# Another order of turns, first-layer units and convolution tiles on TensorE in a convolution tower of six steps

## The edit

UNITS gets another order: (G0, 0) goes ahead of ("L0", 1), and (G1, 1) ahead of ("L0", 4). On TensorE ("L0", 6) opens a step, layer 0's other units move among the tiles, the two turns of G1 have the last two tiles of G3 between them, and the two turns of G3 follow each other behind five tiles of G2, with gram_turn behind both. The high half of (G3, 0) goes from VectorE to ScalarE in the steps. The filler matmuls of step six, 6 of 512 and 6 of 256 columns at two places, become 8 of 384 columns at one. The amount of useful work is the same.

```diff
--- before.py
+++ after.py
@@ -56,16 +56,15 @@
 
 
 
-UNITS = [("L0", 6), ("L0", 7), (G2, 0), (G2, 1), ("L0", 0), ("L0", 1), (G0, 0), ("L0", 2), (G0, 1), ("L0", 3),
-         (G1, 0), ("L0", 4), (G1, 1), ("L0", 5), (G3, 0), (G3, 1)]
+UNITS = [("L0", 6), ("L0", 7), (G2, 0), (G2, 1), ("L0", 0), (G0, 0), ("L0", 1), ("L0", 2),
+         (G0, 1), ("L0", 3), (G1, 0), (G1, 1), ("L0", 4), ("L0", 5), (G3, 0), (G3, 1)]
 BEHIND = [1] * 4 + [0] * 12
 UNIT = {kind: u for u, kind in enumerate(UNITS)}
 BANK = [0, 1, 2, 0, 1, 2, 0, 1, 2, 0, 1, 2, 0, 1, 2, 1]
 STAGE = [u % 4 for u in range(16)]
 
 
-VECTOR_CASTS = [[], [UNIT[G2, 1]], [], [], [UNIT[G3, 0]]]
-VECTOR_HIGH = [u for place in VECTOR_CASTS for u in place]
+VECTOR_HIGH = [UNIT[G2, 1]]
 
 
 TILES = {G0: [(1, t) for t in range(8)], G1: [(1, t) for t in range(8, 16)],
@@ -79,7 +78,7 @@
 PIECE = 3
 
 
-STEP_FILL = {(1, "z"): 6, (STEPS, (4, 4)): 6, (STEPS, (6, 2)): 6}
+STEP_FILL = {(1, "z"): 6, (STEPS, (5, 3)): 8}
 
 FILL = {"projection": 4, "layer 3 norm": 5, "layer 3 gelu": 4, "layer 4 norm": 12, "layer 4 gelu": 9, "layer 5 norm": 11, "layer 5 gelu": 6,
         "layer 6 norm": 10, "token norm": 9, "layer 6 gelu": 3, "last norm": 9, "experts norm": 6, "experts input": 3}
@@ -662,22 +661,10 @@
                     keep_busy(count, Y[1][:, first:first + tiles, :].rearrange("p t c -> p (t c)"), tiles)
 
             def step(n):
-                if n == 1:
-                    conv(G0, n, 2, 2)
-                else:
-                    conv(G0, n, 0, 4)
-                if n == 1:
-                    layer0(6, n)
-                    conv(G0, n, 4, 2)
-                    layer0(7, n)
-                    conv(G0, n, 6, 2)
-                else:
-                    layer0(6, n)
-                    if active(G0, n):
-                        conv(G0, n, 4, 3)
-                    layer0(7, n)
-                    if active(G0, n):
-                        conv(G0, n, 7, 1)
+                layer0(6, n)
+                conv(G0, n, 0 if n > 1 else 2, 4 if n > 1 else 2)
+                layer0(7, n)
+                conv(G0, n, 4, 4)
                 turn(G2, 0, n)
                 if active(G1, n):
                     conv(G1, n, 0, 1)
@@ -686,39 +673,40 @@
                     conv(G1, n, 1, 2)
                 layer0(0, n)
                 if active(G1, n):
-                    conv(G1, n, 3, 3)
+                    conv(G1, n, 3, 2)
+                turn(G0, 0, n)
                 layer0(1, n)
-                turn(G0, 0, n)
                 if active(G1, n):
-                    conv(G1, n, 6, 2)
+                    conv(G1, n, 5, 2)
                 layer0(2, n)
+                if active(G1, n):
+                    conv(G1, n, 7, 1)
                 if active(G3, n):
-                    conv(G3, n, 0, 4)
+                    conv(G3, n, 0, 2)
                 turn(G0, 1, n)
+                layer0(3, n)
                 if active(G3, n):
-                    conv(G3, n, 4, 1)
-                layer0(3, n)
+                    conv(G3, n, 2, 2)
                 keep_busy_before("z", n)
                 if n <= GRAM_LAST:
                     gram_z(n)
                 if active(G3, n):
+                    conv(G3, n, 4, 1)
+                turn(G1, 0, n)
+                if active(G3, n):
                     conv(G3, n, 5, 2)
-                turn(G1, 0, n)
+                turn(G1, 1, n)
                 layer0(4, n)
-                turn(G1, 1, n)
                 layer0(5, n)
                 if active(G2, n):
-                    conv(G2, n, 0, 4)
+                    conv(G2, n, 0, 5)
                 turn(G3, 0, n)
-                if active(G2, n):
-                    keep_busy_before((4, 4), n)
-                    conv(G2, n, 4, 2)
+                turn(G3, 1, n)
                 if 0 < n <= GRAM_LAST:
                     gram_turn(n)
-                turn(G3, 1, n)
                 if active(G2, n):
-                    keep_busy_before((6, 2), n)
-                    conv(G2, n, 6, 2)
+                    keep_busy_before((5, 3), n)
+                    conv(G2, n, 5, 3)
 
             layer0(0, 0)
             layer0(1, 0)
@@ -937,11 +925,6 @@
                 high_half(dve, u, n)
                 low_half(dve, u, n)
 
-            def cast(place, n):
-                for u in VECTOR_CASTS[place]:
-                    if unit_active(u, n - BEHIND[u]):
-                        high_half(dve, u, n)
-
             def centre_mean(taps):
 
                 chained(nc.vector.reduce_sum(Wsum[:, taps], W[:, taps, :], AX.X))
@@ -978,16 +961,15 @@
             def step(n):
                 if active(G2, n - 1):
                     norm(G2, n - 1, begun=True)
-                cast(0, n)
                 if active(G0, n):
                     norm(G0, n)
                 if n == 2:
                     dve.wait_ge(w_high, 1)
                     nc.vector.tensor_tensor(WL[:, rest, :], W[:, rest, :], WH[:, rest, :], ALU.subtract).then_inc(weights_ready, 1)
-                cast(1, n)
+                if unit_active(UNIT[(G2, 1)], n - BEHIND[UNIT[(G2, 1)]]):
+                    high_half(dve, UNIT[(G2, 1)], n)
                 if active(G1, n):
                     norm(G1, n)
-                cast(2, n)
                 if n <= GRAM_LAST:
                     gram_q(n)
                 if n == 1:
@@ -1000,7 +982,6 @@
                 elif n <= GRAM_LAST:
                     gram_rsqrt(n)
                     early_split(*EARLY_SPLITS[2])
-                cast(3, n)
                 if n == JOIN_STEP:
                     for _ in join:
                         pass
@@ -1008,7 +989,6 @@
                     first_statistics(G2, n)
                 if n <= GRAM_LAST:
                     gram_scale(n)
-                cast(4, n)
 
             def centre_projection():
```

## The computation

```python
# layer l of 7: taps 10, 3, 3, 3, 3, 2, 2; strides 5, 2, 2, 2, 2, 2, 2; 128 channels
for w, g, b, s in zip(conv_ws, ln_gs, ln_bs, strides):
    h = _conv1d(h, w, s)
    h = jnp.swapaxes(h, -2, -1)
    h = _fp32_layernorm(h, g, b)          # over the 128 channels
    h = jnp.swapaxes(h, -2, -1)
    h = jax.nn.gelu(h, approximate=False)
h = jnp.swapaxes(h, 1, 2)
out = _fp32_layernorm(h, fln_g, fln_b) @ proj_w + proj_b
# then one attention block and one block of experts on these tokens
h = h + attn(_layernorm(h));  h = h + ffn(_layernorm(h))
```

## Where the time went without the edit

| what | value |
| --- | --- |
| median of 3 runs | 254.69 us (254.68 to 255.06) |
| the profiled execution | 254.9 us, span 253.1 us |
| TensorE matmul (PE) busy | 227.3 us, 90% of the span |
| VectorE (DVE) busy | 202.3 us, 80% |
| ScalarE (ACT) busy | 163.8 us, 65% |
| GpSimd (POOL) busy | 141.4 us, 56% |

### One profiled run, no edit

How to read it: one execution, slowest core, us unless ns; L and a number is a source line. 1 busy time by engine, 2 the same in 40 slices (tenths; PEclk the granted TensorE clock), 3 DMA queues, 4 the chain that set the end, 5 groups by cost and what they waited for, 6 DMA issues and landing times. The chain is left out here.

```text
span 253.1 us, 7020 instructions; the slowest of 8 cores (252.5 to 253.1 us)
## 1 busy us (share of the span) xinstructions
PE 227.3 (90%) x2644; PEld 179.3 (71%) x2644; DVE 202.3 (80%) x677; ACT 163.8 (65%) x309; POOL 141.4 (56%) x166
## 2 busy tenths in 40 slices
PE   4988988998999999999979989899998896979994
PEld 1738767977898899899969987555445673846763
DVE  0689899988888798889857998967568968868975
ACT  2147793899299868958995563757275697655440
POOL 3525698569578949776895844393870050003341
PEclk9999999999999999999999999999999999599999
DMA  6711510240033013002600000000000000000001
GB/s 137 208 32 63 159 33 17 55 132 23 21 101 100 0 36 104 4 14 60 185 1 3 5 3 0 3 1 0 0 3 0 0 4 1 4 0 3 0 3 47
DMA packets 8394, 9.88 MB, mean 39 GB/s; under 512 B 1981, under 2 KB 7048, under 8 KB 8360
## 3 DMA queue, kind: packets, MB, share of 16 engines
q1 hardware_dynamic: 7976, 9.03, 13.0%
q10 hardware_dynamic: 384, 0.40, 0.8%
HBM read 7.78 MB, written 0.29 MB: 32 GB/s over the span
## 5 line engine op out<-in xcount | busy, mean ns | idle before, releaser
L442 POOL TENSOR_TENSOR act<-gelu,act 128x512 f16<-128x512 f32 (+2 forms) x91 | 94.8, 1050 | 42.0 <-ACT act L406 31.2
L603 PE MATMUL Y<-conv_w_high,act 128*128 128x128 f16 x1104 | 103.9, 219 | 3.4 <-POOL act L442 2.9
L603 PE MATMUL Y<-conv_w_low,act 128*128 128x128 f16 x552 | 96.0, 219 | 0.0
L603 PEld LDWEIGHTS Y<-conv_w_high,act 128*128 128x128 f16 x1104 | 87.6, 98 | 6.7 <-POOL act L442 4.5
L1098 ACT ACTIVATE gelu<-E,ident_and_gains,gain_scaled 128x512 f32<-128x512 f32 (+2 forms) x91 | 68.2, 756 | 37.1 <-PE E L647 18.8
L603 PEld LDWEIGHTS Y<-conv_w_low,act 128*128 128x128 f16 x552 | 54.1, 98 | 3.3
L406 ACT ACTIVATE act<-gelu 128x512 f16<-128x512 f32 (+2 forms) x81 | 48.8, 610 | 0.8 <-POOL act L434 0.6
L870 DVE BATCH_NORM_STATS2 stats<-Y 128x6 f32<-128x256 f32 x96 | 36.4, 419 | 6.1 <-PE Y L603 5.7
L625 PE MATMUL E<-ident_and_gains,scaled 128*128 128x128 f32 x186 | 28.9, 277 | 4.4 <-DVE scaled L886 3.8
L886 DVE TENSOR_TENSOR scaled<-Y,rsqrt_g 128x512 f32<-128x512 f32 (+3 forms) x49 | 30.5, 659 | 0.9
L2017 POOL TENSOR_TENSOR hidden_low<-hidden,hidden_high 128x384 f16<-128x384 f32 x9 | 8.4, 932 | 34.4 <-ACT hidden_high L1736 34.4
(11 more groups left out here) (428 smaller groups left out, 428.8 us busy)
## 6 DMA issues: line engine op xcount, KB each, us to landing
windows_stacked<-windows_high_low SPq DMA_DIRECT2D x33, 40.0 KB
raw<-in_w SPq DMA_DIRECT2D x6, 192.0 KB, 2.9
raw<-in_w SPq DMA_DIRECT2D x12, 96.0 KB, 2.7
raw<-in_w SPq DMA_DIRECT2D x3, 288.0 KB, 4.1
windows<-in_windows SPq DMA_DIRECT2D x5, 160.0 KB, 2.9
windows_turned<-in_windows_turned SPq DMA_DIRECT2D x5, 160.0 KB, 2.5
conv_w<-in_wconv SPq DMA_DIRECT2D x1, 640.0 KB, 9.7
conv_w<-in_wconv SPq DMA_DIRECT2D x2, 192.0 KB, 8.7
```

Of the source, the lines that this page charges most:

```text
L442: ins = ops.tensor_tensor(act_cols(layer, 1, col, cols, s), gelu_place(u, n)[:, c:c + cols], act_cols(layer, 0, col, cols, s), ALU.subtract)
L603: last = nc.tensor.matmul(Y[YPAIR[g]][:, n, :], src[:, part, c:c + 255:2], wt_part[:, w + tap, :], start=(k == 0), stop=(k == 3 * taps - 1))
```

## Expected

It took TensorE to bound the full steps; about 0.7 us each in steps two to four, 1.0 in five, about 0.5 in six, nothing in one: 3.6 us, 3.3 kept, giving 251.4 us, between 249.7 and 253.3.

## Timing with the edit

New time over old: 0.9852, so faster.

The changed kernel takes 251.38 us (median of 4 runs, 251.25 to 251.75) against 254.88 us of the kernel before in the same job: ratio 0.9852, 95% interval 0.983 to 0.9873, that is 3.8 us by the ratio, 3.2 to 4.3 us by its interval (the two medians lie 3.5 us apart). The profiled execution has a span of 249.6 us on its slowest core, core 6. Lines of the changed kernel are numbered a little lower (L624 for L625, L602 for L603, L646 for L647, L874 for L886, L403 for L404).

A forecast was written before the change was run, and what follows sets the result against it.

The forecast's parts named there:

- TensorE bounds the full steps, so only its idle time can be won: Full steps, 99 to 122 us: matmuls fill 22.16 of 23 us; an order wins only idle time, 0.84 us in step four.
- The fifth G2 tile ahead of the turn, and gram_z one tile sooner, close the 0.63 us gap: Before the turn of (G3, 0): one more G2 tile gives about 0.6 us; VectorE's scaling ends up to 0.4 us sooner.
- Two tiles between the turns of G1, and (G1, 1) ahead of layer 0's unit 4: Bank of ("L0", 5) gets 0.6 us more; low half of (G1, 1) avoids 1.05 us of GpSimd work ahead of it.
- The cast off VectorE "feeds the norms of G2 and G0": High half of (G3, 0): VectorE loses a 0.43 us cast and 0.19 us wait before those norms; ScalarE has room.
- the sum: Gains over steps one to six added up to 3.6 us, of which 3.3 us was kept.
- new wait at the fifth G2 tile: That tile needs the low half of (G1, 0) earlier than before; 3.3 us kept of 3.6.
- Step five: Fifth step: 0.47 us gap at ("L0", 5) and 0.86 us before the sixth G2 tile; gain put at 1.0 us.
- The way to a slower kernel: Low half of (G1, 0) late every step: about 1 us wait instead of 0.84, later first step, 256 us; slower chance 0.08.
- Step one, which the sum put at nothing: First step, bound by gelus and low halves: no gain claimed.

## Afterwards

### Why the prediction was right, and where its reasons were not

The main cause of the 3.8 us is that the change closed gaps of TensorE in the steps: with the same work steps two to five went from 91.67 to 88.43 us (3.24 us less, with TensorE idle for 2.25 us, not 4.79), and step six up to the tail gave 0.57 us more. Neither the tiles nor the cast does that alone. With all tiles new but the cast back on VectorE 1.3 us of the gain was left; with the cast moved but the old placing of the G3 and G2 tiles 1.0 us; with the cast moved and nothing else, nothing (ratio 1.0011).

**TensorE bounds the full steps, so only its idle time can be won: right.** In 23 us of steps four and five it was busy for 22.16 us with 329 matmuls, and after the change for 22.88 us with 339. The 0.63 us ahead of the turn of (G3, 0) and the 0.21 us at layer 0's unit 5 in step four are gone, as are 0.47 and 0.86 us in step five.

**The fifth G2 tile ahead of the turn, and gram_z one tile sooner, close the 0.63 us gap: right.** From the start of G1's scaling to the start of G3's it was 6.20 us (100.91 to 107.11) and is 5.82 us (99.47 to 105.29), the 0.4 us predicted. With that one G3 tile put back ahead of gram_z it is 6.03 us, a wait of 0.21 us comes back ahead of the turn, and steps two to five take 0.34 us longer. With all the old tiles the whole 0.63 us comes back. So the fifth tile does most of it, and the part of gram_z is seen in the trace alone: the timed intervals of the two kernels overlap.

**Two tiles between the turns of G1, and (G1, 1) ahead of layer 0's unit 4: right.** Unit 5 no longer waits in steps three to five; with the old tiles, which put nothing between those turns, it waits 0.22 and 0.59 us in steps four and five. With the tiles kept and the old order of the two units the seventh G2 tile of step five waits 0.43 us, and steps two to five take 0.86 us longer. (The prediction calls it the sixth tile; it is number 6 counted from 0, the first that reads (G1, 1).)

**The cast off VectorE "feeds the norms of G2 and G0", with no term in the sum: the weakest step.** The sum treated it as a help on the side. It is a condition of the whole. The new order asks for the turn of (G0, 0) one tile and one unit sooner and moves the turn of (G3, 0) one tile later in the step. A cast on VectorE behind gram_scale waits for GpSimd's copy of edge columns, and it then begins 0.75 and 1.27 us after G2's last tile in steps four and five, against 0.53 and 0.55 us in the kernel before. The norms of G2 and G0 stand behind it. With the cast put back TensorE waits 0.41, 0.34 and 0.64 us at the turn of (G0, 0) in steps four to six; steps two to five lose 1.29 us, and step six loses 1.32 us and is then 0.75 us longer than in the kernel before. The price of this part, 2.6 us, was in none of the prediction's terms; the sum held only because it reckoned with a kernel that had the cast moved already.

**Sizes.** By step, on the same core:

| step | predicted | measured |
| --- | --- | --- |
| one | nothing | 0.31 longer |
| two, three, four | 0.7 each | 0.62, 0.61, 0.59 |
| five | 1.0 | 1.42 |
| six | 0.5 | 0.57 |
| new wait at the fifth G2 tile | -0.3 in all | 0.77, 0.36, 0.29 and 0.55 in steps two, three, four and six, in the numbers above |

(Steps two to five are from ("L0", 6), at 44.06, 67.28, 90.02, 113.13, 135.73 before and 41.62, 64.22, 86.35, 108.87, 130.05 after.) The wait at the fifth tile was foreseen but mis-sized: 0.3 us in all were set aside, and it took 2.0 us, most of it in steps two and six. Step five was mis-sized the other way: its 1.33 us of listed waits all went, not 1.0. That 251.4 us came so close to 251.38 us is in part luck: its terms were off by some tenths each, and the errors largely cancel.

**The way to a slower kernel**, a wait of 1 us at the fifth tile in every step, did not come: on core 1 it never passed 0.77 us and is 0.29 us in step four.

**What carries nothing:** with the first half of the step put back (layer 0's unit 6 behind four G0 tiles, unit 1 ahead of the turn of (G0, 0)) steps two to five took 88.51 us against 88.43. Starting unit 6 sooner, where ScalarE had sat idle for 2.32 us behind step four before the change, bought nothing that can be seen.

**Step one, which the sum put at nothing, became 0.3 us longer.** On the cores that keep the full granted clock there, G0's first scaling came 9.08 to 9.17 us after layer 0's unit 4 before and 9.68 to 9.76 us after the change, and ("L0", 7) of step two 0.3 us later than before, set off for the tiles. With the cast moved alone the first of these stretches is nearly as before (9.09 to 9.28 us on the seven cores at full clock); with the old G3 and G2 tiles, or with the old first half of the step, 0.3 to 0.4 us stay. So with the old tiles 1.7 us were won in steps two to six, but 0.31 us went in step one, 0.16 us ahead of it and 0.13 us in the tail, and the span of core 1 fell by 1.1 us, near the 1.0 us (0.5 to 1.4) of the timed runs.

**Open:** which part of the change costs the 0.3 us in step one. Open too is how much of step six's 0.57 us comes from its filler, which has 1,536 columns less: it wasn't changed by itself.

### What to carry to other kernels

When one engine bounds a loop, list its gaps in one steady turn of the loop, with what ends each; that list, and not the engines' busy shares, says what an order can win and about how much. A reordering that closes gaps takes slack from the next engine, so ask of each of its instructions that waits for something else (here a cast that waits for a copy on GpSimd) what now stands behind it, and when that is wanted. Undoing a part and doing it alone are two different experiments: this cast was worth 2.6 us in the new order and nothing in the old.

### What was unexpected of the hardware

In the profiled execution of the changed kernel the granted clock fell right after the start on cores 5, 6 and 7 (0.66, 0.62 and 0.66 from 18 to 21 us) and stayed at 1.00 there on cores 0 to 4. Busy time by stretch on core 6, and then on core 1, from 18 to 21 us (the clock is the figure behind POOL's):

```profile
18.00:21.00 3.00, 2.14 (x17) 1.95 (x17) 2.86 (x7) 1.97 (x4) 1.09 (x1) 0.62 0.26 79
```

```profile
18.00:21.00 3.00, 2.21 (x25) 1.73 (x26) 2.86 (x8) 2.22 (x4) 1.18 (x2) 1.00 0.31 102
```

A mean of 0.62 lies between the two levels, 2.4 GHz and 1.2 GHz, so part of the stretch ran at the lower. From 20 to 22 us it was 0.50. From 12 to 18 us TensorE of core 6 had been busy for 4.62 us, with its longest wait, 0.89 us, ahead of a matmul at 14.09, and that of core 1 for 5.15 us. The first scaling of G0 came at 28.25 us on core 6, 1.08 us later than in the kernel before, and at 27.66 us on core 1, 0.13 us sooner. The same fall is in three more profiled executions, on one core each: with the old tiles, with the cast back and with the cast alone (clock 0.65 to 0.77 from 18 to 21 us). It is on core 7 in the first and on core 1 in the other two, and it comes with the old order as with the new; in the one profiled execution of the kernel before no core has it. Its price can be read: from layer 0's unit 4 to G0's first scaling the changed kernel takes 9.68 to 9.76 us on its five cores at full clock and 10.59 to 10.62 us on the other three, 0.9 us more. With the cast alone, on core 1, it is 10.61 us against 9.09 to 9.28 us on the other cores. It may be part of why the span of core 6 fell by 3.2 us only and that of core 1 by 4.0 us; but core 7, with the same fall, ended at 249.0 us, and core 3, without it, at 249.5.

The convolution's matmuls of 128 columns keep a steady pace of 56 ns: from ("L0", 6) at 108.87 to ("L0", 7) at 111.10 lie one matmul of 512 columns, 0.22 us, and 36 of 128, 2.01 us, each with a weight load of its own. The Trainium skill, "TensorE: Matmul & The Clock Gate", section "Back-to-back issue gap", gives about 81 ns for such pairs in a sustained stream and 56 ns for an isolated gap; here the measurement decides, and the stream runs at the isolated figure.
